# Attention and channel mix on one core: the weighted product of a head three slots behind its scores, with layer norm and a scaled bias on ScalarE

## The edit

- The weighted product of a head is made three slots behind its transposed scores instead of two, and comes first in the slot, ahead of the transposed scores. The high and low f16 probabilities have four buffers each instead of two (the f32 ones keep two).
- VectorE adds the two parts of the weighted product into the free end of the same PSUM bank instead of an SBUF tile, and multiplies by the reciprocal sums from there. The division of a pair of heads moves from the even to the odd slots, and TensorE waits for the finished division, not only for its reads, ahead of using a bank again.
- The layer norm of x is `rstd * x + centre` on ScalarE, two activations at the end of slot 15; VectorE only makes `centre = -mean * rstd`. The addition of eps goes to GpSimd, ahead of the power that makes `rstd`.
- The bias of the keys is scaled on ScalarE instead of VectorE.
- VectorE's wait ahead of the variance is earlier in slot 12.

```diff
@@ -58,6 +58,8 @@
     MAX_UNIT = 2.0 ** 15
     TINY = 1e-30
     FOLD = 32
+    HALVES = 4
+    LAG = 3
     EXPONENT = 0x7F800000
     PAIRS = C // 2
     HP = H // PAIRS
@@ -101,7 +103,9 @@
         stats = sb("stats_a", [P, T, 6], F32)
         mean_var = sb("mean_var_a", [P, T, 2], F32)
         var_eps = sb("var_eps_a", [P, T], F32)
+        eps = sb("eps_a", [P, T], F32)
         rstd = sb("rstd_a", [P, T], F32)
+        centre = sb("centre_a", [P, T], F32)
         ctx_raw = [sb(f"ctx_raw{i}", [P, C, S], F32) for i in range(2)]
         largest = sb("largest", [P, 5], F32)
@@ -127,10 +131,9 @@
         row_max = sb("row_max", [P, H, T], F32)
         max_row = sb("max_row", [H * T, P], F16)
         probs = [sb(f"probs{i}", [P, T, S], F32) for i in range(2)]
-        probs_hi = [sb(f"probs_hi{i}", [P, T, S], F16) for i in range(2)]
-        probs_lo = [sb(f"probs_lo{i}", [P, T, S], F16) for i in range(2)]
+        probs_hi = [sb(f"probs_hi{i}", [P, T, S], F16) for i in range(HALVES)]
+        probs_lo = [sb(f"probs_lo{i}", [P, T, S], F16) for i in range(HALVES)]
         inv_sum = sb("inv_sum", [P, HG, T], F32)
-        o_sum = sb("o_sum", [P, HG, T, HD], F32)
         o_first = [sb(f"o_first{i}", [P, T, HC, HD], F32) for i in range(2)]
         o_rest = [sb(f"o_rest{c}", [P, T, HC, HD], F32) for c in range(1, C)]
         o_hi = [sb(f"o_hi{j}", [P, C, P], F32R) for j in range(T)]
...
@@ -389,7 +395,7 @@
         def _(pool):
             def probs_rest(b, n, u):
                 pool.wait_ge(probs_ready, H * b + u + 1)
-                nc.gpsimd.tensor_tensor(probs_lo[u % 2][:, :, :], probs[u % 2][:, :, :], probs_hi[u % 2][:, :, :],
+                nc.gpsimd.tensor_tensor(probs_lo[u % HALVES][:, :, :], probs[u % 2][:, :, :], probs_hi[u % HALVES][:, :, :],
                                         ALU.subtract).then_inc(probs_lo_ready, 1)
             def context_lo(b, n, half):
@@ -421,8 +427,10 @@
                         bias(s - 3, n - 3, (k - 10) // 4)
                     if k == 13 and has(n + 1):
                         if n == -1:
-                            pool.wait_ge(consts, 1)
-                        pool.wait_ge(ln_step, 5 * (s + 2))
+                            pool.wait_ge(consts, 2)
+                        pool.wait_ge(ln_step, 2 * T * (s + 2))
+                        nc.gpsimd.tensor_tensor(var_eps[:, :], mean_var[:, :, 1], eps[:, :], ALU.add).then_inc(var_ready, 1)
+                        pool.wait_ge(var_ready, s + 2)
                         nc.gpsimd.tensor_tensor(rstd[:, :], var_eps[:, :], minus_half[:, 0:T], ALU.pow)\
                             .then_inc(rstd_ready, 1)
                     if has(n - 2):
@@ -437,9 +445,9 @@
                 if u == 0:
                     act.wait_ge(units_ready, 3 * (b + 1))
                 act.wait_ge(st_psum, H * b + u + 1)
-                if n > 0 or u >= 2:
-                    act.wait_ge(pv_psum, H * b + u - 1)
-                nc.scalar.activation(probs_hi[u % 2][:, :, :].rearrange("p a t -> p (a t)"), st_bank[u % 2][:, :],
+                if n > 0 or u >= HALVES:
+                    act.wait_ge(pv_psum, H * b + u - HALVES + 1)
+                nc.scalar.activation(probs_hi[u % HALVES][:, :, :].rearrange("p a t -> p (a t)"), st_bank[u % 2][:, :],
                                      ACT.Exp, scale=exp_scale[:, n % 2:n % 2 + 1])
             def exp(b, n, u):
@@ -463,6 +471,8 @@
                     act.wait_ge(bound_step, 11)
                 if n > 0:
                     act.wait_ge(saved[pair], DMA_INC * b)
+                if done is k_psum:
+                    act.wait_ge(bk_ready, b + 1)
                 for c in range(2 * pair, 2 * pair + 2):
                     at = (c % 2) * S
                     last = nc.scalar.activation(parts[:, c, 0, :], bank[:, at:at + S], ACT.Identity, bias=bias[:, c:c + 1])
@@ -478,11 +488,21 @@
             def context_hi(b, n, half):
                 cs = slice(half * C // 2, (half + 1) * C // 2)
                 if half == 0:
-                    act.wait_ge(scale_step, 4 * (b + 1))
+                    act.wait_ge(scale_step, 3 * (b + 1))
+                    if n >= 1:
+                        act.wait_ge(k_lo_ready, 2 * b)
+                    nc.scalar.activation(bk_scaled[:, :], bk_sb[:, :], ACT.Copy, scale=ctx_scale[:, n % 2:n % 2 + 1])\
+                        .then_inc(bk_ready, 1)
                     if n >= 2:
                         act.wait_ge(v_psum, 2 * (b - 1))
                 raw, scale = ctx_raw[n % 2][:, cs, :], ctx_scale[:, n % 2:n % 2 + 1]
                 nc.scalar.activation(ctx_hi[n % 2][:, cs, :], raw, ACT.Copy, scale=scale).then_inc(ctx_hi_ready, 1)
+
+            def normalised(b):
+                act.wait_ge(centre_ready, b + 1)
+                for j in range(T):
+                    nc.scalar.activation(x_sb[j][:, :], x_sb[j][:, :], ACT.Identity, bias=centre[:, j:j + 1],
+                                         scale=rstd[:, j:j + 1]).then_inc(xn_ready, 1)
             def output_hi(b, n, j):
                 act.wait_ge(ot_psum, 2 * b + j + 1)
@@ -538,11 +558,15 @@
                         split_hi("v", mix_raw["mix_v"], mix_hi_ready["v"])
                     if k in (8, 11) and has(n + 1):
                         context_hi(s + 1, n + 1, (k - 8) // 3)
+                    if k == 15 and has(n + 1):
+                        normalised(s + 1)
+
             run(act, step)
         @block.vector
         def _(dve):
             nc.vector.memset(minus_half[:, :], -0.5).then_inc(consts, 1)
+            nc.vector.memset(eps[:, :], EPS).then_inc(consts, 1)
             nc.vector.memset(ones_row, 1.0).then_inc(consts, 1)
             for i in range(2):
                 nc.vector.memset(v_sb[i][:, :, :, VW - 1:VW], 1.0).then_inc(consts, 1)
@@ -666,13 +690,10 @@
                     dve.wait_ge(units_ready, 3 * (b - 1))
                 nc.vector.tensor_scalar(ctx_unit[:, at], ctx_top[:, :], k_bound[:, 0:1], k_bound[:, 1:2], ALU.mult,
                                         ALU.add).then_inc(scale_step, 1)
-                dve.wait_ge(scale_step, 4 * b + 1)
+                dve.wait_ge(scale_step, 3 * b + 1)
                 power_of_two(ctx_unit[:, at], scale_step)
-                dve.wait_ge(scale_step, 4 * b + 2)
+                dve.wait_ge(scale_step, 3 * b + 2)
                 nc.vector.reciprocal(ctx_scale[:, at], ctx_unit[:, at]).then_inc(scale_step, 1)
-                dve.wait_ge(scale_step, 4 * b + 3)
-                nc.vector.tensor_scalar(bk_scaled[:, :], bk_sb[:, :], ctx_scale[:, at], None, ALU.mult)\
-                    .then_inc(scale_step, 1)
             def units(b, n):
                 at = slice(n % 2, n % 2 + 1)
@@ -686,14 +707,16 @@
                     .then_inc(units_ready, 1)
             def normalise(b, n, grp):
-                bank = pv_bank[grp % 2][:, 0:HG * T * VW].rearrange("p (u v) -> p u v", v=VW)
+                used = HG * T * VW
+                bank = pv_bank[grp % 2][:, 0:used].rearrange("p (u v) -> p u v", v=VW)
+                summed = pv_bank[grp % 2][:, used:used + HG * T * HD]
                 chunk, h = grp * HG // HC, grp * HG % HC
                 out = o_chunk(n, chunk)[:, :, h:h + HG, :].rearrange("p j h d -> p h j d")
                 dve.wait_ge(pv_psum, H * b + HG * (grp + 1))
                 if n > 0 or grp > 0:
                     dve.wait_ge(o_ready, G * b + grp)
                 nc.vector.reciprocal(inv_sum[:, :, :].rearrange("p h j -> p (h j)"), bank[:, :, VW - 1]).then_inc(pv_read, 1)
-                nc.vector.tensor_reduce(o_sum[:, :, :, :].rearrange("p h j d -> p (h j) d"),
+                nc.vector.tensor_reduce(summed.rearrange("p (u d) -> p u d", d=HD),
                                         bank[:, :, 0:VW - 1].rearrange("p u (i d) -> p u d i", i=VPARTS),
                                         AX.X, ALU.add).then_inc(pv_read, 1)
                 if grp == 0 and n >= 2:
@@ -701,7 +724,7 @@
                 elif h == 0 and chunk > 0 and n > 0:
                     dve.wait_ge(ot_psum, 2 * b)
                 dve.wait_ge(pv_read, 2 * (G * b + grp + 1))
-                nc.vector.tensor_tensor(out, o_sum[:, :, :, :],
+                nc.vector.tensor_tensor(out, summed.rearrange("p (h j d) -> p h j d", h=HG, j=T),
                                         inv_sum[:, :, :].unsqueeze(3).to_broadcast([P, HG, T, HD]),
                                         ALU.mult).then_inc(o_ready, 1)
@@ -742,7 +765,7 @@
             def statistics(b, n):
                 if n > 0:
-                    dve.wait_ge(ln_step, 5 * b)
+                    dve.wait_ge(ln_step, 2 * T * b)
                 for j in range(T):
                     dve.wait_ge(x_in[j], DMA_INC * (b + 1))
                     nc.vector.bn_stats(stats[:, j, :], x_sb[j][:, :]).then_inc(ln_step, 1)
@@ -750,14 +773,11 @@
             def variance(b):
                 for j in range(T):
```

(44 more changed lines are left out.)

## The computation

```python
def _layernorm(x, axis=-1, eps=1e-05):
    m = jnp.mean(x, axis=axis, keepdims=True)
    v = jnp.var(x, axis=axis, keepdims=True)
    return (x - m) / jnp.sqrt(v + eps)
...
    Q = query @ Wq.T + bq          # query: _layernorm(x); key, value: ctx
    K = key @ Wk.T + bk
    V = value @ Wv.T + bv
    ...
    energy = jnp.einsum('bhqd,bhkd->bhqk', Q, K) / scale
    attn = jax.nn.softmax(energy, axis=-1)
    x = jnp.einsum('bhqk,bhkd->bhqd', attn, V)
    return x @ Wo.T + bo
...
    x = x + jnp.tanh(g_xattn[0]) * _L0_xattn_ref(_layernorm(x, axis=-1), ctx_1024, ctx_1024, ...)
    x = x + jnp.tanh(g_ffn[0]) * _L0_ffn_ref(_layernorm(x, axis=-1), ...)
```

## Where the time went without the edit

| what | value |
|---|---|
| time, median of 3 runs | 3736.92 us (3734.78 to 3737.57) |
| the profiled execution | 3739.3 us, span 3737.5 us |
| TensorE (PE) busy | 3529.8 us, 94% |
| VectorE (DVE) busy | 2949.7 us, 79% |
| ScalarE (ACT) busy | 2287.4 us, 61% |
| GpSimd (POOL) busy | 2081.0 us, 56% |
| mean granted clock of TensorE | 0.99 |

### One profiled run, no edit

The page is one execution under the profiler, slowest core; times in us unless marked ns, Lnnn a source line. Parts: engine busy times, 40 slices in busy tenths (PEclk is TensorE's granted clock), DMA queues, the critical chain, the costliest instruction groups (busy, mean ns, idle before and its releaser), DMA issues. The chain is left out here.

```text
span 3737.5 us, 84242 instructions
## 1 busy us (share of the span) xinstructions
PE 3529.8 (94%) x27796; PEld 2916.7 (78%) x27796; DVE 2949.7 (79%) x6025; ACT 2287.4 (61%) x3978; POOL 2081.0 (56%) x1766
## 2 busy tenths in 40 slices
PE   5999999999999999999999999986999999999999
PEld 4778888787887878888787888865777777777777
DVE  6888888888888888888888888876666676666764
ACT  2777777777777777777777777764444444444443
POOL 3676676767667676766767676663332323333232
PEclk9999999999999999999999999987999999999999
DMA  4434343443434444343444434331211212112121
GB/s 137 119 109 142 111 131 116 123 130 108 139 113 130 117 118 135 108 136 114 127 121 114 139 108 135 110 108 47 68 65 48 67 45 67 64 48 67 45 67 45
DMA packets 412454, 377.84 MB, mean 101 GB/s; under 512 B 31857, under 2 KB 326897, under 8 KB 412402
## 3 DMA queue, kind: packets, MB, share of 16 engines
q1 hardware_dynamic: 412402, 377.16, 34.3%
HBM read 242.30 MB, written 134.22 MB: 101 GB/s over the span
## 5 line engine op out<-in xcount | busy, mean ns | idle before, releaser
L392 POOL TENSOR_TENSOR probs_lo<-probs,probs_hi 128x512 f16<-128x512 f32 x1024 | 1210.9, 1188 | 706.1 <-ACT probs L449 705.9
L442 ACT ACTIVATE probs_hi<-bank,exp_scale 128x512 f16<-128x512 f32 x1024 | 704.5, 688 | 564.0 <-PE bank L868 542.4
L449 ACT ACTIVATE probs<-bank,exp_scale 128x512 f32<-128x512 f32 x1024 | 704.4, 688 | 0.0
L740 DVE TENSOR_REDUCE row_max<-bank 128x2 f32<-128x512 f32 x1024 | 670.3, 680 | 7.7 <-PE bank L884 7.4
L1206 POOL TENSOR_TENSOR tanh_r<-tanh_r,y_sb 128x512 f32<-128x512 f32 x128 | 201.6, 1583 | 598.4 <-DVE tanh_r L1325 594.0
L884 PE MATMUL bank<-k_stack,q_stack 96*128 96x256 f16 x2048 | 398.7, 276 | 52.1 <-DVE row_max L740 45.1
L843 PE MATMUL bank<-q_stack,k_stack 97*128 97x256 f16 x2048 | 403.0, 278 | 3.9 <-ACT probs L449 2.3
L865 PE MATMUL bank<-v_sb,probs_hi 128*128 128x65 f16 x2048 | 315.3, 194 | 77.4 <-POOL probs_lo L392 71.6
L1217 ACT ACTIVATE kact<-bank 128x512 f32<-128x512 f32 x128 | 76.5, 598 | 412.6 <-PE bank L1375 412.4
L914 PE MATMUL bank<-ctx_hi,wk_hi 128*128 128x256 f32 x1024 | 310.3, 303 | 12.6 <-POOL ctx_lo L401 11.3
L865 PEld LDWEIGHTS bank<-v_sb,probs_hi 128*128 128x128 f16 x2048 | 197.4, 96 | 148.4 <-issue 79.8
(11 more groups left out here) (164 smaller groups left out, 10853.1 us busy)
## 6 DMA issues: line engine op xcount, KB each, us to landing
k_stack<-parts_dram SPq DMA_DIRECT2D x384, 128.0 KB, 2.9
q_stack<-parts_dram SPq DMA_DIRECT2D x384, 128.0 KB, 2.9
ctx_raw<-in_ctx_t SPq DMA_DIRECT2D x64, 512.0 KB, 4.5
x_sb<-in_x SPq DMA_DIRECT2D x128, 256.0 KB, 3.3
parts_dram<-parts_k SPq DMA_DIRECT2D x128, 256.0 KB, 3.0
parts_dram<-parts_q SPq DMA_DIRECT2D x128, 256.0 KB, 2.5
res<-in_x SPq DMA_DIRECT2D x128, 256.0 KB, 2.8
x_dram<-res SPq DMA_DIRECT2D x128, 256.0 KB, 3.0
```

The lines of the kernel that those rows point to most:

```text
L392: nc.gpsimd.tensor_tensor(probs_lo[u % 2][:, :, :], probs[u % 2][:, :, :], probs_hi[u % 2][:, :, :], ALU.subtract).then_inc(probs_lo_ready, 1)
L442: nc.scalar.activation(probs_hi[u % 2][:, :, :].rearrange("p a t -> p (a t)"), st_bank[u % 2][:, :], ACT.Exp, scale=exp_scale[:, n % 2:n % ...
L449: nc.scalar.activation(probs[u % 2][:, :, :].rearrange("p a t -> p (a t)"), st_bank[u % 2][:, :], ACT.Exp, scale=exp_scale[:, n % 2:n % 2 ...
L740: nc.vector.tensor_reduce(row_max[:, u, :], s_bank[u % 2][:, :].rearrange("p (j t) -> p j t", j=T), AX.X, ALU.max).then_inc(max_ready, 1)
```

## Forecast, written ahead of the run

It took TensorE to bound the attention pass, with about 36.9 us of own work a step; ending 1.57 us of waits over some 62 steps gives 97 us, less about 10 us, hence 3650 us, range 3627 to 3700 us.

## Measured

New time over old: 0.9643, so faster.

The changed kernel takes 3602.95 us, median (3599.84 to 3604.16), against 3736.39 us of the kernel before: a ratio of 0.9643 with a 95% interval of 0.9631 to 0.9655, so 133 us or 3.6% faster. The forecast of 3650 us had the direction and fell 47 us short of the gain.

What follows compares the result with a forecast made beforehand.

Steps and rivals of the forecast that it cites:

- the wait on the row maxima: Attention pass, behind the key bias slot: TensorE's 31.2 us wait in 2000 us for VectorE, 0.60 us a step, should go.
- the key bias: Scaling on VectorE right ahead of its late maximum: removing its 0.95 us outweighs the 0.60 us that TensorE waits there.
- TensorE's own work of 36.9 us a step as the floor: Attention pass: once the waits end, about 36.9 us of each 38.5 us step stays on the path as TensorE's work.
- the 1.57 us a step: Attention pass: both named TensorE waits, 0.97 and 0.60 us a step, end; 97 us over some 62 steps.
- the 10 us: Deduction of about 10 us for new short stalls at bank reuse after a division, and for end steps keeping their waits.
- The order inside the slot: Rival: a bare 0.1 us weight load in 16 slots, 62 steps costs 99 us; about 3799 us; slower had chance 0.06.
- The lag's end of the late waits: Late in the step: one slot more, about 2.4 us, for GpSimd's low probabilities ends waits of at most 0.6 us.
- GpSimd's eps: Eps addition moved to GpSimd: costs it perhaps another 0.7 us, sized by the power beside it.
- The channel mix: The part after the attention pass: predicted not to change.

## Review

### Why the direction was right and the gain half as large again

The kernel takes 3602.95 us in place of 3736.39 us, a ratio of 0.9643 (0.9631 to 0.9655). The forecast was 3650 us, with 3627 to 3700 us as its range, so a gain of 87 us where 133 us was measured.

**Main cause.** The gain comes from two parts that need each other: the longer lag of the weighted product, and the work taken off VectorE. With VectorE's relief alone, and the old lag, buffers and order, the kernel took 3681.8 us, 57 us less than the 3738.7 us of the kernel before beside it. With the lag and the buffers alone it took 3721.2 us, 17.5 us less. Both together, with the old order inside the slot, took 3581.8 us, 157 us less: 82 us more than the sum of the two. The new order then gives 21 us of that back by the medians, 24 us by the ratios, and what stays is the 133 us. The lag and the four buffers were moved only together.

**Why they need each other.** With the lag alone, TensorE no longer waited for GpSimd's low probabilities, nor by its matmuls' records for row maxima, but stood still for 1.66 us a step at the transposes of x, behind the residual and the layer norm at the end of VectorE's work. Its steady step was 38.51 us, against 38.55 us before. With the relief alone, the wait on the row maxima ended by the matmuls' records and the one on the low probabilities stayed (47.5 us between 400 and 2300 us, as against 48.2 us before).

**VectorE's relief was a sum of parts.** The forecast set the key bias, 0.95 us just ahead of one late maximum, against the wait on the row maxima. Of the pieces that were moved back, none carries the gain. With the layer norm put back on VectorE the changed kernel took 3624.9 us (22 us more; the wait on the low probabilities grew from 27.5 to 42.6 us between 400 and 2300 us), and with the sum of the parts put back in SBUF 3638.4 us (35 us more). The lag with only the layer norm moved to ScalarE took 3683.9 us, 37 us less than the lag alone. And the price of the key bias wasn't its own: with the lag alone it stayed on VectorE, took 0.23 us in place of 0.95 us, and the matmuls' wait on the row maxima was gone all the same. The key bias, the eps and VectorE's earlier wait in slot 12 weren't moved back one at a time, so their own shares stay open.

**The step that failed: TensorE's own work of 36.9 us a step as the floor.** The forecast took the 1.57 us a step that the idle column names as all of TensorE's waiting, and the rest of the step, 36.9 us, as its own work that stays. The changed kernel's step is 36.51 us and still has stalls in it. Measured from start to start, TensorE stalled 2.93 us a step before and 1.38 us after, and its own work was 35.62 us before and 35.13 us after. A matmul's record is longer than its share of the pipeline, so every wait is shown some 0.16 us shorter than it is (0.60 us for a stall of 0.76, 0.55 for 0.73, 0.41 for 0.58), and waits of up to about a quarter of a microsecond aren't shown at all. The weight loads of the scores waited for row maxima 191 times between 400 and 2300 us, the matmuls 49 times by their records.

So two things were missed, and one of them didn't show in the sum. The forecast let all of 1.57 us of stalls end, 97 us; in fact 1.55 us of 2.93 us ended, 99 us over 64 steps. That these agree is luck: the stalls were nearly twice as large, and half of them stayed. What the number missed is the own work, which fell by 0.49 us a step, 31 us over 64 steps, where the forecast had it fixed, and the 10 us that it took off for new stalls and for the ends of the pass. With the 2 us between 97 and 99 that is 43 of the 47 us. With the order inside the slot put back the own work was 35.62 us as before, the stalls fell by 2.40 us a step, and the kernel took 3581.8 us.

A high busy time said little of the room that was left, and this agrees with the Trainium skill, Perfetto Trace Analysis, "Identifying the Most-Contended Engine", which holds matmul busy time to be a poor measure of how close TensorE is to its limit, as matmuls are pipelined. Here the profile gave 94% busy, and with the changed kernel's scores first in the slot the steady step was 6% shorter (36.15 against 38.55 us) with the same matmuls. The Trainium skill gives as the reason that pipelined instructions look smaller in the trace; here the records are longer than their share, 0.19 us at a spacing of 0.03 us, and it is this that covers the waits.

**The order inside the slot: priced with the wrong sign in one half, and not seen in the other.** The forecast feared that the new order would bare a weight load of 0.1 us in every slot. It did the opposite: the weighted product and the transposed scores take 0.36 us at best where they took 0.43 to 0.45 us, in the five slots in which the transposed scores come right before an f32 product, and up to 0.03 us less in the four slots with a transpose. That is the 0.49 us a step of own work. But the stalls are 0.85 us a step larger than with the scores first, and the net is a loss: the changed kernel with only the old order put back took 3581.8 us, ratio 0.9580 (0.9564 to 0.9596). ScalarE's waits for the transposed scores fit this, 179.9 us with the weighted product first and 144.9 us with the scores first. That one late low probability holds ScalarE's next work back as well is what I read from these waits and the program's order; no run took that link apart. The row maxima have a part too: the weight loads of the scores waited 27.4 us for them with the weighted product first, and 0.4 us with the scores first.

**The lag's end of the late waits.** The forecast had both of GpSimd's waits gone. In the changed kernel 27.5 us of them are left, where 48.2 us were, in the last and first slots of a step; with the scores first it is 11.2 us. The step held in direction, and the order took part of it back.

**GpSimd's eps.** It was sized at 0.7 us from the power beside it and takes 0.20 us. No run moved it alone.

**What held.** The channel mix didn't change: it starts 135.5 us earlier, for a span that is 136.5 us shorter.

### What to carry to other kernels

Where TensorE is over 90% busy with short pipelined matmuls, sum its stalls from start to start and look at what its weight loads wait for, since idle time by the records can hide half of the waiting. Don't add up the gains of two remedies each read from its own wait: here one alone gave 17.5 us, the other 57 us, and both 157 us, because with the first alone a new wait of 1.66 us a step took the place of the two old ones. And where a producer and a consumer of the same chain share an in-order queue, try the one that starts the others' work first, even if the other order packs the queue better: here the other order packed 0.49 us a step better and cost 0.85 us in stalls. Last, before pricing a small VectorE operation by its duration, see whether it starts inside a GpSimd operation: moved in time, the same one took 0.23 us in place of 0.95 us.

### What the runs showed of the hardware that I had not expected

- The same 128x128 f32 division on VectorE took 0.29 us with one factor in PSUM, whether GpSimd worked or not. With both in SBUF it took 0.29 us where no GpSimd operation ran beside it, 0.83 us on average where one ran throughout (205 of 307 in the kernel with the sum back in SBUF), and up to 1.29 us with the lag alone. The Trainium skill, GPSIMD Engine Reference, "1. Specifications", says that GpSimd shares its SBUF interfaces with VectorE and contends with instructions that have two SBUF inputs; these runs agree.
- Tiny operations with operands in SBUF waited out GpSimd's subtraction. In the kernel before, the 128x4 scaling of the key bias started 0.23 us into a subtraction and ended 0.03 us behind its end in each of 49 steps, so it took 0.95 us; with the lag alone it started when 0.11 us of the subtraction was left, and took 0.23 us. The 128x2 product that makes `centre` started 0.06 us into one and took 1.12 us, 52 times of 52, as long as the normalisation of a whole 128x512 tile had taken on average (1.14 us). On ScalarE the scaling took 0.30 us; the 128x2 addition took 0.85 us on VectorE and 0.20 us on GpSimd itself.
- Two f16 matmuls of 256 columns ahead of an f32 product take 0.14 us from their start to its start, where eight short ones take 0.22 us. I read it as the f32 weight load hiding behind the long ones; the runs show the sums, not the load by itself.
